# Other SBUF rows for the stacked K and Q parts of a gated cross-attention and expert kernel

### What does this kernel compute?

```python
def xattn(q, k, v, Wq, Wk, Wv, Wo):             # q (8,512,256), k = v = ctx (8,1601,256)
    qh = (q @ Wq.T).reshape(B, N, 16, 16).transpose(0, 2, 1, 3)
    kh = (k @ Wk.T).reshape(B, L, 16, 16).transpose(0, 2, 1, 3)
    vh = (v @ Wv.T).reshape(B, L, 16, 16).transpose(0, 2, 1, 3)
    attn = softmax(einsum('bhnc,bhlc->bhnl', qh * D ** -0.5, kh), axis=2)   # over the queries n
    attn = attn / sum(attn, axis=-1, keepdims=True)
    return einsum('bhnl,bhlc->bhnc', attn, vh).transpose(0, 2, 1, 3).reshape(B, N, D) @ Wo.T

x = x + tanh(g_xattn) * xattn(layernorm(x), ctx, ctx, Wq, Wk, Wv, Wo)
x = x + tanh(g_ffn) * ffn(layernorm(x), router_w, w1, w2)     # top 2 of 8 experts, gelu
```

### Which lines change?

Block `blk` of a stack, K and Q alike, goes into the 16 adjacent partitions from `16 * blk`, where it went into every eighth partition from `blk`. Number, size and order of the transfers and their DRAM side stay as they are, and so do all other instructions; the sum over 128 rows has the same terms in another order.

```diff
             def load_stacks(b, g):
                 for blk in range(BLOCKS):
-                    rows = slice(blk, P, BLOCKS)
+                    rows = slice(blk * DH, (blk + 1) * DH)
                     heads = slice(g * GH * DH, (g + 1) * GH * DH)
                     sp.dma_start(q_stack[rows, g, :, :], q_parts_dram[b % 2, Q_PART[blk], heads, :].rearrange(
```

### Where does the old version spend its time?

How to read it: one execution, slowest core, us unless ns; L and a number is a source line. 1 busy time by engine, 2 the same in 40 slices (tenths; PEclk the granted TensorE clock), 3 DMA queues, 4 the chain that set the end, 5 groups by cost and what they waited for, 6 DMA issues and landing times. The chain is left out here.

```text
span 1914.7 us, 35084 instructions
## 1 busy us (share of the span) xinstructions
PE 1679.4 (88%) x9776; PEld 890.3 (46%) x9888; DVE 1405.0 (73%) x2269; ACT 1290.6 (67%) x3634; POOL 559.3 (29%) x837
## 2 busy tenths in 40 slices
PE   5589889889989989988998997887199999999997
PEld 3223233233323323323332331212199999999997
DVE  1488999989989889998998989997344444444443
ACT  2499989989989998998999999997011111111111
POOL 5141152235135125222513512212312222222222
PEclk8899999999999999999999999999599999999999
DMA  5915414432521541343253143112612222222222
GB/s 154 224 33 139 123 54 113 124 90 77 160 83 51 143 137 51 112 128 90 67 169 82 50 128 104 45 67 104 246 31 36 38 35 36 36 36 39 36 36 28
DMA packets 124985, 169.16 MB, mean 88 GB/s; under 512 B 14320, under 2 KB 102256, under 8 KB 124816
## 3 DMA queue, kind: packets, MB, share of 16 engines
q1 hardware_dynamic: 102064, 136.77, 25.4%
q0 software_dynamic: 13344, 17.90, 5.6%
q10 hardware_dynamic: 9408, 12.58, 1.8%
HBM read 117.96 MB, written 49.24 MB: 87 GB/s over the span
## 5 line engine op out<-in xcount | busy, mean ns | idle before, releaser
L660 ACT ACTIVATE w_all<-scores,negmax 128x512 f32<-128x512 f32 (+1 forms) x1664 | 1120.8, 717 | 57.6 <-DVE negmax L811 49.4
L811 DVE TENSOR_REDUCE negmax<-scores 128x2 f32<-128x1024 f32 (+1 forms) x832 | 1001.1, 1216 | 115.1 <-PE scores L550 110.0
L550 PE MATMUL scores<-q_stack,w_all 128*128 128x512 bf16 (+1 forms) x1552 | 480.1, 387 | 137.8 <-ACT w_all L660 120.9
L563 PE MATMUL acc<-w_all,vz 128*32 128x512 f32 (+1 forms) x3328 | 447.9, 611 | 11.0 <-POOL vz L935 9.4
L550 PEld LDWEIGHTS scores<-q_stack,w_all 128*128 128x128 bf16 (+1 forms) x1664 | 113.6, 100 | 615.1 <-ACT w_all L660 486.9
L660 ACT ACTIVATION_READ_ACCUMULATOR w_all<-scores,negmax 128x1 f32 (+1 forms) x1664 | 393.0, 236 | 0.0
L1129 ACT ACTIVATE hidden<-ps_hidden 128x512 f32<-128x512 f32 x142 | 84.8, 597 | 429.5 <-PE ps_hidden L1092 429.5
L935 POOL TENSOR_TENSOR vz<-w_all,rz 128x68 f32<-128x68 f32 (+1 forms) x416 | 125.2, 301 | 840.1 <-DVE rz L797 827.2
L1092 PEld LDWEIGHTS ps_hidden<-rows_t,w_sb 128*128 128x128 f32 x2272 | 266.7, 193 | 5.8 <-DVE rows_t L1156 1.7
L1092 PE MATMUL ps_hidden<-rows_t,w_sb 128*128 128x128 f32 x2272 | 267.5, 276 | 1.3 <-DVE rows_t L1156 1.3
L1105 PE MATMUL ps_y<-w_sb,hidden 128*128 128x256 f32 x1136 | 256.8, 379 | 0.0
(11 more groups left out here) (134 smaller groups left out, 1007.5 us busy)
## 6 DMA issues: line engine op xcount, KB each, us to landing
w_all<-k_parts SPq DMA_DIRECT2D x256, 200.1 KB, 3.3
q_stack<-q_parts SPq DMA_DIRECT2D x256, 64.0 KB, 3.1
w_all<-in_ctx_t SPq DMA_DIRECT2D x8, 1601.0 KB, 6.9
k_parts<-parts SPq DMA_DIRECT2D x42, 300.0 KB, 2.8
w_all<-in_w ACTq DMA_DIRECT2D x12, 1024.0 KB, 11.7
rows<-routed SPq DMA_DIRECT2D x71, 129.0 KB, 2.1
q_parts<-parts SPq DMA_DIRECT2D x14, 384.0 KB, 2.8
k_parts<-parts SPq DMA_DIRECT2D x14, 300.8 KB, 3.4
```

Of the source, the lines that this page charges most:

```text
L550: mm = pe.matmul(scores[0:r, 2 * (u % SLOTS) + j % 2, :], k_stack[:, g, j, lt * P:lt * P + r], q_stack[:, g, j, :], start=True, stop=True)
L563: mm = pe.matmul(acc[32 * j:32 * j + 32, :], vz[0:r, s % RING, j, :], probs[0:r, s % RING, j, :], start=(lt == 0), stop=(lt == LT - 1))
L660: e = act.activation(probs[0:r, s % RING, j, :], scores[0:r, 2 * (u % SLOTS) + j % 2, :], ACT.Exp, bias=negmax[0:r, u % 4, j % 2:j % 2 + 1 ...
L811: dve.tensor_reduce(negmax[0:r, u % 4, :], scores[0:r, 2 * (u % SLOTS):2 * (u % SLOTS) + 2, :], AX.X, ALU.max, negate=True).then_inc(negma ...
```

### What were the times without the change?

| what | before |
|---|---|
| median of three runs | 1916.93 us |
| lowest, highest | 1916.48, 1920.48 us |
| profiled execution | 1916.48 us, span 1914.7 us |
| PE busy | 1679.4 us (88%) |
| DVE busy | 1405.0 us (73%) |
| ACT busy | 1290.6 us (67%) |
| POOL busy | 559.3 us (29%) |
| K stack loads | 256 of 200.1 KB, 3.3 us to landing (median) |
| Q stack loads | 256 of 64.0 KB, 3.1 us to landing (median) |

### Did it help?

The kernel now needs 0.92% more time.

With adjacent partitions the kernel takes 1933.47 us (median of six, 1930.76 to 1943.5) against 1918.12 us (median of six, 1914.03 to 1920.48): ratio 1.0092, 95% interval 1.0067 to 1.0116. It is slower, by about 17.6 us if the ratio is taken (0.92% of 1918.12) and by 15.4 us between the two medians; either is less than half of the 38 us forecast. The profiled execution took 1939.25 us, longer than five of the six, so the difference of the two traces, 22.8 us in span, is larger than that of the medians.

A forecast was written before the change was run, and what follows sets the result against it. ScalarE and VectorE set the pace in steady attention, with stack loads exposed only at batch 0's start. First stack +10 us (a few slack), stacks 1 to 3 +30.6, later batches 0 to 1 each: about +38, so 1955 us, range 1924 to 1974.

The forecast's parts named there:

- what limits the loads: Stack loads: 204 GB/s is a limit of the 16 partitions reached, not engines or DRAM; adjacent partitions narrow it further.
- where it is exposed: Start of batch 0: stacks 1 to 3 add 30.6 us, nearly all to ScalarE's 15.0 us wait for a K store.
- 0 to 1 us in each of six later batches: Later batches: one stack load ahead of a K store makes it up to 6 us late; ScalarE sees 0 to 1.
- the term for the rate: Stack loads: half the rate, about 104 GB/s, so one 2.16 MB stack takes 20.8 us in place of 10.6.
- the slack of a few us: Behind the first stack: stores, context load and next loads come 10 us later, of which a few are slack.
- a way to no slowdown at all: Rival: engines set 204 GB/s at these packet sizes, or neighbouring loads overlap enough; time stays 1917 us (within 0.2%: 0.15).

### Why the direction was right and the size wrong

**The main cause.** Adjacent partitions slow the stack loads from 204 to about 130 to 139 GB/s, and this is paid before and early in batch 0, where four stacks of 2.16 MB load with too little work beside them to hide them. With adjacent rows in batch 0 alone the kernel took 1.0107 of the time before (1.0060 to 1.0155), as much as the full change (1.0092, 1.0067 to 1.0116); with adjacent rows in all other batches alone, 1.0009 (0.9995 to 1.0023). In the profiled executions of the kernel before and after, the third K chunk (a column block of the next batch's K, which ScalarE writes) starts 22.99 us later, and the whole span is 22.8 us longer. The medians of all executions differ by 15.4 us.

**Right: what limits the loads.** The prediction read the 204 GB/s as a limit of the partitions that a transfer reaches, not of the DMA engines or of DRAM, and expected it to fall. The same bytes in the same order, from the same DRAM rows, ran at 130 to 139 GB/s into 16 adjacent partitions and at 206 GB/s into every second partition of a range of 32, where the kernel took 1919.34 us, ratio 1.0016. The bytes are the same in all three, and the packets to one in 124986. So neither nearness nor the DRAM side sets the rate. The Trainium skill, SBUF — State Buffer, section "Door 1: The DMA port swizzle", says that four neighbouring partitions share a port, that partitions 32 apart share one too, and that 16 adjacent ones reach four ports and 32 reach eight. By that rule every eighth partition and every second of 32 reach eight ports alike, and the traces agree: 204 and 206 GB/s. Issuing these loads allows little more (270 kB in two issues of 0.64 us, an estimate of 211 GB/s), so part of the likeness could come from there; but from 88 to 92 us, when all loads had been issued, both kernels still moved 199 and 198 GB/s at full DMA share.

**Right: where it is exposed.** The prediction put nearly all of the loss into the start of batch 0, and the two experiments by batch bear it out. ScalarE's wait there for the first K store grew from 15.0 to 28.4 us, and its wait for the stores behind the first stack from 2.5 to 11.1 us. It had allowed 0 to 1 us in each of six later batches, and this was not used: from 222 to 1180 us the DMA share rose from 0.35 to 0.60 and ScalarE waited for no store of K parts in either.

**Wrong: the term for the rate.** The prediction took 104 GB/s for a stack, as half of 204 (which is 102): 20.8 us in place of 10.6, four times +10.2. From 68 to 112 us of the kernel after, where stacks load, the mean was 135 GB/s: 16.0 us for a stack, +5.4. The first stack, with the stores behind it, moved the start of the next from 57.23 to 64.64 us, 7.4 us; the other three at +5.4 make 16.2. Together that is 23.6 us, and the trace shows 22.99. So the rate is the term that was mis-sized. A smaller miss is the slack of a few us that the prediction allowed behind the first stack: the 7.4 us show none. The medians lost less than the profiled execution, which was one of the slower; how fast their stacks loaded was not seen.

**What 104 left out.** Loads that follow one another overlap. The prediction named such overlap only as a way to no slowdown at all and left it out of its sum; it did not remove the slowdown but took off about half of it (+5.4 us a stack in place of +10.2). Adjacent blocks 16 partitions apart were replaced by pairs 32 apart, with all transfers otherwise alike: the rate was 119 to 122 GB/s, going up and down between 107 and 140, and the time 1.0172 of that before (1.0138 to 1.0205). With six K and Q pairs of loads in a row on such a shared range, the rate fell to 105 to 108 GB/s, about half of 204, and rose once in 14 us, when the loads passed to the next range (to 151 and 149 for 2 us). So half is right for a range by itself, and the change never loads one for long: a block's pair of transfers is 264 KB, 2.5 us at 107 GB/s, and the next goes elsewhere. That single DMA engines run ahead into the next block is inferred from these rates and was not shown engine by engine. The Trainium skill, SBUF — State Buffer, section "Can I just issue two DMAs to hit both halves?", tells of +6% for two concurrent transfers 64 partitions apart and says that they serialize; here, with many queued transfers of 16 partitions each, the rate was 130 to 139 GB/s against 105 to 108 on one range, and the measurement decides for this case.

**Still open.** The rate into adjacent rows differs between executions: with adjacent rows in batch 0 alone the profile showed 165 to 177 GB/s for the very loads that ran at 130 to 139 in the profile of the full change, and the times of four executions spread from 1927.13 to 1945.06 us. How far the DMA engines drift apart may differ from one execution to the next; that was not measured. For the same reason a rate from one profile is less sure than a ratio from many executions. Placing four blocks in a row on ranges that share nothing gave 1.0112 (1.0082 to 1.0142), no better than the change.

### What carries over to other kernels?

When a tile is filled by transfers of 16 partitions, choose their stride by the ways into SBUF that it reaches: every second or every eighth partition loaded at 204 to 206 GB/s here, adjacent ones at 130 to 139 in the profile of the change. Price a slower load only in the stretches where it is exposed, here one stretch, before and early in batch 0, out of eight batches. And do not price a queue of transfers at the rate of one of them alone: measure the rate with its neighbours, as their overlap was worth a fifth to a third here (130 to 139 GB/s against 105 to 108).

### What did the runs show that was not expected?

Issuing became cheaper while moving became slower: a stack load took 0.59 us of the SyncE queue with every eighth or every second partition, and 0.43 us with adjacent ones while the queue was not full. Here it gained nothing. Before the change the loads of stacks 1 to 3 (48 transfers from 57.23 to 88.17 us, 0.64 us each, 6.49 MB) were therefore close to what could be issued, 210 GB/s, as well as to what could be moved. Two stretches of the kernel before, early in the first stack and behind the last issue, tell the two apart:

```profile
37.00:40.00 3.00, 1.63 (x5) 0.68 (x4) 0.58 (x1) 0.51 (x1) 2.92 (x4) 1.00 0.83 219
...
88.00:90.00 2.00, 0.00 (x0) 0.00 (x0) 0.00 (x0) 0.00 (x0) 0.00 (x0) 0.50 1.10 209
90.00:92.00 2.00, 0.00 (x0) 0.00 (x0) 0.00 (x0) 0.00 (x0) 0.00 (x0) 0.50 1.04 189
```

In the first the DMA engines were not full, so issuing was the nearer limit; in the second no load was left to issue and the rate still did not rise, so moving was.
